# A recurrent layer with a gated feed-forward branch on one core: one down unit and the first forms of the next set moved into the last inner tile, another order of loads at the turn, another order of prepared weights

## The edit

One more down unit of half a (`ND - 3`) is spread over the products of the last inner tile; its last two quarters go ahead of piece 4. ScalarE and VectorE form the first entries of the next pair's first set inside that tile. At the turn TensorE multiplies unit `ND - 2`, then the first wide product, then unit `ND - 1`, then the second wide product and three units of half b in a row (`QUARTERS`). The sync engine issues the load of unit `ND - 1` inside the last tile and the first load of half b ahead of the store of the hidden tile. Tables move the forming of later sets by a step or part of one. In pair 1 the raw matrices are loaded an inner tile earlier, and the two units that need no sums are split first (`PREP_ORDER`).

```diff
+LATER_SPREAD_AT[FT - 1] = len(LATER_A) - 3
-LAST_DOWN_WKV = {1: ((7, 4),), 2: ((7, 5), (7, 8)), 3: ((7, 6),), 4: ((7, 7),)}
+LAST_DOWN_WKV = {3: ((7, 4),), 4: ((7, 5), (7, 8)), 5: ((7, 6),), 6: ((7, 7),)}
-WIDE_PREV_AT = {2: (0, 1), 3: (2, 3), 4: (4, 5), 5: (6, 7)}
-WIDE_MIX_AT = {3: (0, 1), 4: (2, 3), 5: (4, 5), 6: (6, 7)}
+WIDE_PREV_AT = {2: (0, 1), 3: (2, 3, 4, 5), 4: (6, 7)}
+WIDE_MIX_AT = {3: (0, 1), 4: (2, 3, 4, 5), 5: (6, 7)}
-WIDE_MADE_AT = {6: (0, 1), 7: (2,)}
-WIDE_LOW_AT = {4: (0,), 5: (1,), 7: (2, 3), 8: (4, 5), 9: (6,)}
+WIDE_MADE_AT = {5: (0, 1), 6: (2,)}
+WIDE_LOW_AT = {4: (0,), 5: (1,), 6: (2, 3), 7: (4, 5), 8: (6,)}
+PREP_ORDER = (0, 3, 1, 2)
-QUARTERS = [4, 12]
+QUARTERS = [0, 12]
...
             def load_prep(jj):
                 if jj:
-                    sp.wait_ge(prep_lo, 4 * jj)
+                    sp.wait_ge(prep_lo, 4 * jj - 2)
+                    sp.wait_ge(prep_sum, 4 * jj)
...
             def prepare(j):
-                if (j - PREP_FROM) % 2 == 0 and 0 <= j - PREP_FROM < 2 * WIDE_UNITS:
-                    load_prep((j - PREP_FROM) // 2)
+                if j % 2 == 0 and j < 2 * WIDE_UNITS:
+                    load_prep(j // 2)
...
             def up_step(s, j):                      # sync engine
                 next_units(s, j, 2)
+                if j == FT - 1:
+                    next_down(s, j)
                 next_units(s, j, 3)
-                next_down(s, j)
+                if j < FT - 1:
+                    next_down(s, j)
...
             def down_step(s, n):                    # sync engine
                 if is_last(s):
-                    if n == 0:
-                        load_down_a(s, ND - 1)
...
-                if n == 10:
+                if n == (7 if is_last(s) else 10):
                     load_residual(s, 1)
             def wide_step(s, m):                    # sync engine
                 if m == 0:
-                    load_down_a(s, ND - 1)
+                    load_down_b(s, 0)
                     store_hidden_b(s, FT - 1)
-                    load_down_b(s, 0)
+                    load_hidden_b(s, HIDB)
                     load_down_b(s, 1)
-                    load_hidden_b(s, HIDB)
...
             def up_step(s, j):                      # TensorE
...
+                after = {2: (0,), 5: (1,), 3: (2,), 4: (3,)}
+                if not is_first(s) and j == FT - 1:
+                    after = {2: (0,), 5: (1,), 3: (2, 3)}
+                for piece in PIECES:
+                    product(s, j, piece)
+                    if i is not None and piece in after:
+                        down_a(s, i, after[piece])
...
             def pair(s):                            # TensorE
-                if not is_first(s):
-                    down_a(s, ND - 3, range(TT))
                 down_a(s, ND - 2, range(TT))
                 if is_wide(s + 1):
-                    down_a(s, ND - 1, range(TT))
                     for g in range(7 * WIDE_UNITS):
                         wide_product(s, g)
+                        if g == 0:
+                            down_a(s, ND - 1, range(TT))
...
             def up_step(s, j):                      # ScalarE
+                turning = j == FT - 1 and is_wide(s + 1)
+                if turning:
+                    hidden_a_hi(s, ND - 2)
+                    set_previous(s + 1, 0, 0)
+                    set_previous(s + 1, 0, 1)
...
+                if turning:
+                    set_previous(s + 1, 0, 2)
+                elif j:
                     hidden_a_hi(s, down_at(s, ("w2", j - 1)))
...
                 copy_sum(s, j, 7, u_three)
+                if turning:
+                    set_high(s + 1, 0, 0)
                 gate_a_silu(s, j)
...
             def wide_turn(s):                       # ScalarE
-                set_previous(s + 1, 0, 0)
-                set_previous(s + 1, 0, 1)
+                set_previous(s + 1, 0, 3)
+                set_high(s + 1, 0, 1)
+                hidden_a_hi(s, ND - 1)
                 gate_b_silu(s, FT - 1)
-                hidden_a_hi(s, ND - 1)
...
             def up_step(s, j):                      # VectorE
+                if j == FT - 1 and is_wide(s + 1):
+                    for i in range(3):
+                        set_mixed(s + 1, 0, i)
...
             def wide_turn(s):                       # VectorE
-                set_mixed(r, 0, 0)
+                set_low(r, 0, 0)
+                set_mixed(r, 0, 3)
                 hidden_a(s, FT - 1)
-                set_mixed(r, 0, 1)
                 hidden_a_lo(s, ND - 1)
+                set_low(r, 0, 1)
                 hidden_b(s, FT - 1)
...
```

More of the change, by code:

```diff
@@ L405, in prep_source @@
         def prep_source(unit):
-            jj, i = divmod(unit, 4)
-            return {0: raw[0], 1: raw[2], 2: raw[3], 3: raw[1][:, C // 2:]}[i]
+            return {0: raw[0], 1: raw[2], 2: raw[3], 3: raw[1][:, C // 2:]}[PREP_ORDER[unit % 4]]
         def prep_place(unit):
-            wide = slice(0, C // 2 if unit % 4 == 3 else C)
+            wide = slice(0, C // 2 if PREP_ORDER[unit % 4] == 3 else C)
             return prepared[unit % 2][:, :, wide]
@@ L666, in store_prep @@
                 place = prep_place(unit).bitcast(f32)
-                to = u_split[4 * FT + unit][:, 0:C if unit % 4 == 3 else 2 * C].rearrange("p (a c) -> p a c", a=2)
+                jj, i = unit // 4, PREP_ORDER[unit % 4]
+                to = u_split[4 * (FT + jj) + i][:, 0:C if i == 3 else 2 * C].rearrange("p (a c) -> p a c", a=2)
                 sp.dma_start(to, place).then_inc(prep_stored[unit % 2], 16)
@@ L740, in down_step @@
                     store_att_b(s, 1)
-                if is_last(s) and n == 5:
+                if is_last(s) and n == 9:
                     store_att_b(s, 3)
@@ L1499, in up_step @@
                 copy_sum(s, j, 5, p_five)
-                if j:
+                if turning:
+                    set_previous(s + 1, 0, 2)
+                elif j:
                     hidden_a_hi(s, down_at(s, ("w2", j - 1)))
@@ L1516, in up_step @@
                     exponentials(s, w)
-                if not first and j in UP_RECTIFY_AT:
-                    rectified(s, UP_RECTIFY_AT[j])
                 if s == 1 and 0 <= j - PREP_FROM < 2 * WIDE_UNITS:
@@ L1521, in up_step @@
                     prep_high(2 * (j - PREP_FROM) + 1)
+                if not first and j in UP_RECTIFY_AT:
+                    rectified(s, UP_RECTIFY_AT[j])
             def prep_high(unit):
-                jj, i = divmod(unit, 4)
-                if i in (0, 3):
+                jj = unit // 4
+                if unit % 4 < 2:
                     act.wait_ge(prep_loaded, 32 * (jj + 1))
@@ L1542, in set_previous @@
                     wait(act, xt_ready, r, 1)
+                elif i == 1:
+                    wait(act, silu_b, s, FT - 1)
+                elif i == 3:
+                    wait(act, silu_a, s, FT)
                 elif i == 2:
@@ L1630, in wide_turn @@
                 hidden_b_hi(s, 1)
+                hidden_b_hi(s, 2)
                 set_high(s + 1, 0, 2)
                 set_high(s + 1, 0, 3)
-                hidden_b_hi(s, 2)
                 set_high(s + 1, 0, 4)
@@ L2248, in wide_turn @@
                 form_made(r, 0, 0)
+                hidden_b_lo(s, 2)
                 form_made(r, 0, 1)
@@ L2251, in wide_turn @@
                 set_low(r, 0, 2)
-                hidden_b_lo(s, 2)
                 set_low(r, 0, 3)
@@ L2260, in wide_step @@
                 wide_sums(s, 2 * m - 1)
-                for i in WIDE_B_AT.get(m, ()):
-                    hidden_b_lo(s, i)
                 for q in (1, 2):
@@ L2270, in wide_step @@
                     form_made(r, SETS, i)
+                for i in WIDE_B_AT.get(m, ()):
+                    hidden_b_lo(s, i)
                 for k in FIRST_SET_LOW_AT.get(m, ()):
```

## The program it belongs to

```python
# x: (4, 2048, 512) float32; fwht: normalised Walsh-Hadamard transform along the last axis
xn = layernorm(x)
shifted = pad(xn, one token)[:, :-1]
xr, xk, xv = (mu * xn + (1 - mu) * shifted for mu in (mu_r, mu_k, mu_v))
r, k, v = xr @ Wr.T, xk @ Wk.T, xv @ Wv.T                  # 512 -> 512 each
att = (sigmoid(r) * wkv_v4(k, v, w, u)) @ Wo.T             # a scan along the tokens
hidden = fwht(silu(xn @ W1.T) * (xn @ W3.T))               # 512 -> 2048
out = x + att + hidden @ W2.T                              # 2048 -> 512
```

## Baseline

| | |
|---|---|
| median of three runs | 2701.36 us |
| the profiled execution's own time / its span | 2703.27 us / 2701.4 us |
| TensorE busy (matmuls) | 2627.9 us, 97% of the span |
| VectorE / ScalarE / GpSimd busy | 2231.7 / 1566.0 / 293.2 us |
| granted TensorE clock, mean | 0.994 of full speed |
| DMA queue of the sync engine | 75.0% of the 16 engines' span |
| load of a down unit (`vring<-d_split`, 512 KB) | median 4.0 us from issue to landing |

### One profiled run, no edit

The page is one execution under the profiler, slowest core; times in us unless marked ns, Lnnn a source line. Parts: engine busy times, 40 slices in busy tenths (PEclk is TensorE's granted clock), DMA queues, the critical chain, the costliest instruction groups (busy, mean ns, idle before and its releaser), DMA issues.

```text
span 2701.4 us, 34162 instructions
## 1 busy us (share of the span) xinstructions
PE 2627.9 (97%) x11400; PEld 2142.7 (79%) x11400; DVE 2231.7 (83%) x2858; ACT 1566.0 (58%) x2306; POOL 293.2 (11%) x228
## 2 busy tenths in 40 slices
PE   8999999999999999999999999999999999999998
PEld 5677778778788878888788887888878888788887
DVE  7878978788879888798878989788887988878773
ACT  6766564556565555665656555565566655565551
POOL 3488800231000000000000000000000000000000
PEclk9999999999999999999999999999999999999999
DMA  7788786899768777687776867778776777766676
GB/s 270 272 313 270 280 284 229 313 311 307 246 235 285 241 256 255 223 272 255 232 265 250 277 225 242 267 249 269 229 248 242 280 254 230 254 231 235 224 243 244
DMA packets 250906, 696.24 MB, mean 258 GB/s; under 512 B 32496, under 2 KB 34032, under 8 KB 250224
## 3 DMA queue, kind: packets, MB, share of 16 engines
q1 hardware_dynamic: 250736, 694.06, 75.0%
HBM read 569.65 MB, written 124.31 MB: 257 GB/s over the span
## 4 chain that ended last, share of the span: by engine, by line
PE 82%; DVE 4%; DMA 4%; ACT 4%; issue 3%; POOL 2%; SPq 0%; ACTq 0%; DVEq 0%
PE gamma L1154 15%; PE gamma L1157 15%; PE gamma L1156 15%; PE acc L1164 9%; PE acc L1166 9%; PE acc L1165 9%; PE alpha L1154 2%; PE alpha L1157 2%; PE alpha L1156 2%; ACT xs_high L1565 2%; DMA vring<-d_split 2%; PE gamma L1238 1%; DMA spilled<-step 1%; PE gamma L1239 1%; PE gamma L1240 1%
## 5 line engine op out<-in xcount | busy, mean ns | idle before, releaser
L1154 PE MATMUL gamma<-xs_high,wring 128*128 128x512 f32 x1640 | 643.6, 392 | 23.5 <-ACT step L1368 10.8
L1157 PE MATMUL gamma<-xs_low,wring 128*128 128x512 f32 x1640 | 640.4, 390 | 0.0
L1156 PE MATMUL gamma<-xs_high,wring 128*128 128x512 f32 x1640 | 639.8, 390 | 0.0
L1368 ACT ACTIVATE step<-gamma 128x512 f32<-128x512 f32 x512 | 305.7, 597 | 554.0 <-PE gamma L1157 527.7
L1164 PE MATMUL acc<-vring,hid 128*128 128x512 f32 x1232 | 483.1, 392 | 25.9 <-DMA vring<-d_split 19.1
L1165 PE MATMUL acc<-vring,hid 128*128 128x512 f32 x1232 | 481.5, 391 | 0.0
L1166 PE MATMUL acc<-vring,hid 128*128 128x512 f32 x1232 | 481.3, 391 | 0.0
L1154 PEld LDWEIGHTS gamma<-xs_high,wring 128*128 128x128 f32 x1640 | 308.8, 188 | 102.1 <-issue 28.8
L1157 PEld LDWEIGHTS gamma<-xs_low,wring 128*128 128x128 f32 x1640 | 308.7, 188 | 65.4
L1156 PEld LDWEIGHTS gamma<-xs_high,wring 128*128 128x128 f32 x1640 | 309.0, 188 | 62.7
L1164 PEld LDWEIGHTS acc<-vring,hid 128*128 128x128 f32 x1232 | 232.3, 189 | 81.3 <-issue 23.8
(11 more groups left out here) (210 smaller groups left out, 4708.1 us busy)
## 6 DMA issues: line engine op xcount, KB each, us to landing
wring<-u_split SPq DMA_DIRECT2D x444, 512.0 KB, 4.5
vring<-d_split SPq DMA_DIRECT2D x288, 512.0 KB, 4.0
raw<-spilled SPq DMA_DIRECT2D x160, 256.0 KB, 4.3
wlast<-u_split SPq DMA_DIRECT2D x148, 256.0 KB, 3.8
spilled<-step SPq DMA_DIRECT2D x128, 256.0 KB, 5.1
u_split<-wring SPq DMA_DIRECT2D x48, 512.0 KB, 4.1
res<-x SPq DMA_DIRECT2D x16, 1024.0 KB, 7.9
out<-res SPq DMA_DIRECT2D x15, 1024.0 KB, 6.8
```

What stands on the lines that cost most here:

```text
L1154: pe.matmul(to[:, :], w[:, 0, col], high, start=fresh and kt == 0, stop=False, skip_group_check=True)
L1156: pe.matmul(to[:, :], w[:, 1, col], high, start=False, stop=False, skip_group_check=True)
L1157: last = pe.matmul(to[:, :], w[:, 0, col], low, start=False, stop=kt == 1, skip_group_check=True)
L1368: act.activation(to, of[:, :], ACT.Copy).then_inc(u_copied, 1)
```

## Forecast, written ahead of the run

It took TensorE to bound the kernel nearly everywhere, so only idle time could return. Turns 8 us net, preparing pair 4, later sets 1.5 and last turn 1.5 summed to 15 us: 2686 us, range 2678 to 2697 us.

## Measured

The changed kernel takes 2670.85 us (median of four runs, 2665.76 to 2671.18), against 2702.03 us for the kernel before (four runs).

A forecast was written before the change was run, and what follows sets the result against it.

The forecast's parts named there:

- 8 us for the turns: Six wide turns between pairs: 13 us of vanished waits for unit ND - 1, less 5 us given back in half b.
- The wait for the last down unit vanishes, 13 us: At each of six wide turns, unit ND - 1 no longer waits for its load: about 2 us each.
- 5 us come back, because three down units of half b now follow each other: Third unit's load has 2.7 us instead of 4.1, waits about 1.8 us; a turn's second wait is now 0.6 to 1.5.
- The change can only return idle time of TensorE: Premise for the whole kernel: TensorE bounds it nearly everywhere, and little of its idle time is within the change's reach.
- The later sets give 1.5 of 4.7 us: TensorE's waits for the forms of later sets sum to 4.7 us; perhaps 1.5 us of that is returned.
- The preparing pair gives 4 us, the last turn 1.5 us: Preparing pair: 4 of 5.4 us of waits behind ScalarE go; last turn: its load, issued earlier, gives 1.5 us.
- It would end slower if VectorE's three mixes in the last tile delayed its sums: Mixes of 0.75 us each make TensorE wait 3 us more in six turns; with other losses 2710 us; slower: chance 0.06.

## Looking back

### Why the prediction was right in its direction and half the size

The main cause: the six wide turns, the order of work between two pairs. From the last inner tile to the second wide unit they took 279.9 us in all before and 260.1 us after, 19.8 us of the 32.3 us between the two traces. With the turn alone put back, the kernel took 0.9948 of the time before instead of 0.9877. Two things had to change together. The load of the last down unit of half a (a down unit is 512 KB of weights, used by twelve matmuls) took 4.3 to 5.3 us from issue to use and had one unit's 2.7 us of matmuls ahead of it; it now has 5.3 us. And the forms of the next set, made by ScalarE and VectorE at the turn, now start inside the last tile, so that a wide product can go ahead of that unit and the hidden tiles of half b come in time. With the lead alone the turns took 292.2 us, longer than before, and the kernel 1.0028 of the time; with the early forms alone they took 278.5 us, and the kernel 0.993.

The forecast had 8 us for the turns, 13 us won less 5 us given back, and 15 us in all.

- *The wait for the last down unit vanishes, 13 us.* Right: the six first matmuls started 14.0 us late in sum before (1.7 to 3.4 us each, from start to start), and none of them late after. The margin is thin: in two of the six turns the load landed 5.1 us after its issue, and in the first turn of two other traces with this order it landed after 5.5 and 5.7 us and cost 0.4 and 0.6 us.
- *5 us come back, because three down units of half b now follow each other.* This is the step that failed. I took 1.8 us of wait for the third unit, from a load of 4.5 us; its load took 3.3 to 3.5 us from issue to first matmul, and the wait was 0.7 to 0.9 us. The waits that it replaced were 6.8 us in six turns before, and 5.0 us were left: a gain of 1.8 us in place of a loss of 5 us. What the waits before ended with was VectorE's low part of that unit's hidden tile: in all six turns the matmul started 0.1 us after it, while ScalarE's part had been done for 1.8 us (the profile names ScalarE for four of the six). That low part stood behind two sums and a low form of the next set; the change puts it ahead of them, a term that the sum lacked.
- *The change can only return idle time of TensorE.* This premise failed too, and the clock was the missing term. After the wait TensorE ran about eight matmuls at half clock in three of six turns before, 0.43 us from start to start instead of 0.23, and its busy time in those turns was 44.3 instead of 42.7 us: about 4.8 us that no idle time shows. The Trainium skill, TensorE: Matmul & The Clock Gate, section "HAM oscillation — how this bites in real kernels", tells of a kernel in which the matmuls of every tile start at the low clock after a wait for DMA. This trace agrees only in part: the waits of 2.1, 2.3 and 3.4 us were followed by the low clock, at most 0.8 us after the matmuls had resumed, and those of 1.7, 2.0 and 2.5 us were not.
- *The later sets give 1.5 of 4.7 us.* Too small: all twelve waits for xs_high went, and each cost 0.56 us, as the delay from matmul start to matmul start, where the row of waits shows 0.4 us: 6.7 of the 7.0 us measured. With their tables alone put back, these stretches took 531.1 us again. There was no ground in the rows for taking a third.
- *The preparing pair gives 4 us, the last turn 1.5 us.* Not settled. The tiles of pair 1 took 6.3 us less in the first pair of traces; with the preparing alone put back, the kernel took 4.4 us more than the changed one beside it, with overlapping intervals. The waits behind ScalarE were 1.3 us in place of 5.0 us there, but 2.7 us of waits for the inner tiles' weights came in their place. The last turn moved by 1.3 us, but took 78.8 us in its old form in another trace.
- *It would end slower if VectorE's three mixes in the last tile delayed its sums.* No such wait shows in the turns. The inner tiles of pairs 2 to 7 took 3.1 us more, but their sums lie between 1138.0 and 1143.5 us over the traces, and the longest is that of the kernel with the turn put back, whose last tile has no mixes; so this is not laid to them.

### What to carry to other kernels

Where two buffers are refilled behind their use, count for each load the matmuls between its issue and its use; a load with less of them than it takes was waited for in every turn here. Then ask what the other engines did under that wait: moving matmuls ahead to give the load its time also takes away their cover, and the wait only changes its name unless their work starts earlier too. The Trainium skill, DMA: Bandwidth & Descriptors, section "Rules for kernel authors", has the first half (issue early, compute, wait late), which the trace bears out with 5.3 us of lead; the second half is what the kernel with the lead alone showed, 12.3 us longer in its turns by the traces and 0.28% slower as a whole. When a wait is put down to an engine, see when that engine's own piece was done: here it was VectorE's, named as ScalarE's. Value a wait from matmul start to matmul start, and look at the busy time behind it, not at the idle time alone.

### What the runs showed of the hardware

- A wait of 2.1 us was followed by half clock (a granted clock of 0.50) in one turn before (at 2309 us), one of 2.5 us was not (at 1986 us). With the lead alone, a wait of 2.2 us was followed by it in each of six turns. In the kernel with early forms but no lead, a wait of 3.2 us was followed by twelve matmuls 0.43 us apart, and one of 3.0 us (at 1330 us) by none.
- A load of 512 KB took 3.3 to 3.5 us from issue to first matmul where it was issued between two matmul blocks (the third unit after), and 4.3 to 5.3 us where it was issued just behind the last tile's loads (the last unit of half a, before).
